# Unread TensorE products at the stages' ends and beginnings, block joints by semaphores alone, and the first layer's zero stores moved up

## The edit

TensorE gets products whose result nobody reads (`stay_awake`), into a free PSUM bank: 14 at unit 2 of `ffn(0)`, 10 at its end, 24 at the beginning of attention, 6 after the first key transposes, 3 after each of the first two query transposes, 8 at attention's end and 10 at the beginning of `ffn(1)`. The blocks of `ffn(0)` and of attention end without GpSimd's drain. In `ffn(0)` the zeros are stored after the second chunk instead of after the last, the third expert's raw weights come at chunk 3 instead of 4, the sixth's to eighth's right after the last chunk, and the first split parts are stored ahead of GpSimd's other work.

```diff
-                with nc.Block() as block:
+                with nc.Block(no_gpsimd_drain=f == 0) as block:
...
+                        def clear_routed():
+                            r_v = r_dram[f].rearrange("(z p r) d -> z p r d", z=8, p=P)
+                            for z in range(8):
+                                sp.dma_start(r_v[z], bcast_at(zero[:], 1, TOPK * ROWS // (8 * P))).then_inc(S["zeroed"], 16)
...
                             sp.dma_start(xn_v[:, TPB * c:TPB * (c + 1), 0:DIM], xn[:, c % XR, :, :]).then_inc(s_xns[c % XR], 16)
-                            if f == 0 and c in (0, 1, 4, 5, 6):
-                                raw_weights((0, 1, 4, 5, 6).index(c))
+                            if f == 0 and c in (0, 1, 3, 5, 6):
+                                raw_weights((0, 1, 3, 5, 6).index(c))
+                                if c == 1:
+                                    clear_routed()
                             if f == 1 and c < 2:
                                 load_parts(c)
-                        r_v = r_dram[f].rearrange("(z p r) d -> z p r d", z=8, p=P)
-                        for z in range(8):
-                            if f == 0 and z == 4:
-                                raw_weights(5)
-                            sp.dma_start(r_v[z], bcast_at(zero[:], 1, TOPK * ROWS // (8 * P))).then_inc(S["zeroed"], 16)
                         if f == 0:
-                            raw_weights(6)
-                            raw_weights(7)
+                            for i in range(5, NE):
+                                raw_weights(i)
+                        else:
+                            clear_routed()
...
+                        if f == 0:
+                            keep_parts(0)
                         pool.wait_ge(S["ms_made"], f + 1)
...
-                            if f == 0 and n in parted:
+                            if f == 0 and n in parted[1:]:
                                 keep_parts(parted.index(n))
...
+                        def stay_awake(bank, rhs, count):
+                            for _ in range(count):
+                                pe.matmul(ps[:, bank, :], sg_s[0][:, 0:P], rhs, start=True, stop=True)
...
+                        if f == 1:
+                            stay_awake(3, sg_s[0][:, 0:512], 10)
                         turn_x(0)
                         for n in range(UNITS + AHEAD + 1):
                             k, s = n % SEG, n // SEG
+                            if f == 0 and n == 2:
+                                stay_awake(PD, xt[0][:, 0:512], 14)
...
+                        if f == 0:
+                            stay_awake(0, sg_s[0][:, 0:512], 10)
...
-                with nc.Block() as block:
+                with nc.Block(no_gpsimd_drain=True) as block:
...
+                        def stay_awake(count):
+                            for _ in range(count):
+                                pe.matmul(ps[:, 0, :], sg_s[0][:, 0:P], sg_s[0][:, 0:512], start=True, stop=True)
...
                             mm.then_inc(A["q_turned"], 1)
+                            if b == 0 and i < 2:
+                                stay_awake(3)
...
                             mm.then_inc(A["k_turned"], 1)
+                            if b == 0:
+                                stay_awake(6)
...
+                        stay_awake(24)
                         turns({"turn_x": turn_x, "project": project, "turn_q": turn_q, "turn_k": turn_k,
...
+                        stay_awake(8)
```

More of the change, by code:

```diff
@@ L412, in _, with keep_parts @@
                             pool.tensor_tensor(rstd[:, tiles], stat[:, 6, tiles], neg_half[:, tiles], ALU.pow).then_inc(S["rstd_made"], 1)
+                        def keep_parts(i):
+                            e = PARTED[i]
+                            pool.wait_ge(S["w_split"], i + 1)
+                            for p in range(2):
+                                pool.dma_start(w_dram[e, p], ws[e % 2][p][:].bitcast(F32)).then_inc(s_wkept[e % 2], 16)
+                        if f == 0:
+                            keep_parts(0)
                         pool.wait_ge(S["ms_made"], f + 1)
@@ L420, in _ @@
                             pool.tensor_tensor(sd_s[1][:], sd_f[:], sd_s[0][:], ALU.subtract).then_inc(S["sd_split"], 1)
[L422 to L427, removed]
                         def low(n):
```

## What the kernel has to compute

```python
def _L0_attn_ref(x, w_qkv, w_proj, q_gain):
    qkv = ternary_linear(x, w_qkv)              # 16 query heads, 4 key heads, 8 wide
    q, k = (rms_norm(q), rms_norm(k))
    q = apply_rotary_emb(q, cos, sin)
    k = apply_rotary_emb(k, cos, sin)
    ...
    probs = jax.nn.softmax(causal scores, axis=-1)
    return ternary_linear(rms_norm(y), w_proj)

def _L0_ffn_ref(x, router_w, rg, ru, rd, sg, su, sd):
    ...                                         # router: best 2 of 8 experts for each row
    gate = jax.nn.silu(jnp.einsum('ech,ehi->eci', xg, rg))
    up = jnp.einsum('ech,ehi->eci', xg, ru)
    eout = jnp.einsum('eci,eih->ech', gate * up, rd)
    routed = jnp.zeros_like(xf).at[dispatch.reshape(-1)].add(contrib.reshape(-1, h))
    shared = jax.nn.silu(x @ sg) * (x @ su) @ sd
    return shared + SCALE * routed.reshape(b, s, h)

x = x + 0.5 * _L0_ffn_ref(_layernorm(x), ...)
x = x + _L0_attn_ref(_layernorm(x), ...)
x = x + 0.5 * _L0_ffn_ref(_layernorm(x), ...)
```

## Baseline

| | before |
|---|---|
| median of 3 runs | 998.93 us (997.95 to 1000.43) |
| the profiled execution's own time | 998.74 us |
| its span in the trace | 997.0 us |
| TensorE (PE) busy | 905.1 us, 91% |
| VectorE (DVE) / ScalarE (ACT) / GpSimd (POOL) busy | 69% / 57% / 44% |
| mean granted TensorE clock | 0.957 of full |

### Profiler output for the unedited kernel

One profiled execution on the slowest core, in us unless ns is written; L12 is line 12 of the kernel. 1 busy time (PEld: TensorE's weight loads), 2 busy tenths in 40 slices (PEclk: granted clock), 3 DMA queues, 4 the chain that ended last, 5 costly groups with the idle time before them and its releaser, 6 DMA issues. The chain is left out here.

```text
span 997.0 us, 16094 instructions
## 1 busy us (share of the span) xinstructions
PE 905.1 (91%) x5419; PEld 665.0 (67%) x5419; DVE 683.1 (69%) x1993; ACT 568.6 (57%) x957; POOL 435.0 (44%) x541
## 2 busy tenths in 40 slices
PE   3979799999993889999999999999879999999998
PEld 2656557999971555556565656565456765899985
DVE  5645688777677577777777777777143477677767
ACT  3655325666635257776768686856545522566652
POOL 2533006675324354555646464633323300777530
PEclk9989899999996579999999999999979999999999
DMA  8189601555060000000000000000041500255408
GB/s 247 59 288 371 215 9 43 153 195 171 27 182 1 1 2 2 2 3 2 2 2 2 2 2 2 2 2 2 1 160 43 179 6 4 51 174 187 159 25 255
DMA packets 83729, 80.62 MB, mean 81 GB/s; under 512 B 14400, under 2 KB 69440, under 8 KB 83648
## 3 DMA queue, kind: packets, MB, share of 16 engines
q1 hardware_dynamic: 74752, 55.08, 18.1%
q0 software_dynamic: 7424, 23.41, 7.0%
q10 hardware_dynamic: 1472, 1.12, 0.4%
HBM read 46.55 MB, written 32.77 MB: 80 GB/s over the span
## 5 line engine op out<-in xcount | busy, mean ns | idle before, releaser
L1503 DVE CUSTOM_DVE_ANT_0 a_unread<-ps,a_causal 128x128 bf16<-128x128 f32 (+3 forms) x512 | 232.1, 488 | 88.7 <-PE ps L1598 85.6
L527 ACT ACTIVATE silu<-ps 128x512 f32<-128x512 f32 (+1 forms) x256 | 132.3, 518 | 235.4 <-PE ps L1026 235.1
L839 DVE TENSOR_TENSOR h<-ps,silu 128x512 f32<-128x512 f32 (+1 forms) x256 | 151.0, 590 | 159.1 <-ACT silu L527 155.1
L1445 ACT ACTIVATE a_pm<-ps 128x1024 f32<-128x1024 f32 x160 | 163.5, 1026 | 60.7 <-PE ps L1617 59.1
L1598 PE MATMUL ps<-a_kt,a_qt 128*128 128x128 f32 (+3 forms) x512 | 162.0, 381 | 9.0 <-DVE a_negm L1503 6.2
L1598 PEld LDWEIGHTS ps<-a_kt,a_qt 128*128 128x128 f32 x512 | 87.0, 197 | 85.5 <-DVE a_negm L1503 56.4
L442 POOL DMA_INDIRECT first<-xn_rows,gidx x80 | 83.1, 1039 | 113.8 <-DVE gidx L797 90.0
L1370 POOL TENSOR_SCALAR_AFFINE_SELECT a_pm<-a_pm 128x512 f32<-128x512 f32 (+1 forms) x160 | 88.4, 565 | 95.5 <-ACT a_pm L1445 95.5
L1617 PE MATMUL ps<-a_qt,a_kt 128*128 128x128 f32 (+3 forms) x512 | 114.3, 335 | 3.2 <-DMA a_qt<-a_nmt 3.2
L455 POOL DMA_INDIRECT routed_rows<-second,sidx x80 | 79.9, 999 | 66.7 <-DVE second L861 45.4
L1631 PE MATMUL ps<-a_pm,a_v 128*32 128x512 f32 (+3 forms) x1024 | 95.9, 449 | 0.0
(11 more groups left out here) (252 smaller groups left out, 1761.1 us busy)
## 6 DMA issues: line engine op xcount, KB each, us to landing
routed_rows<-zero SPq DMA_DIRECT2D x16, 512.0 KB, 6.2
whi<-expert_parts SPq DMA_DIRECT2D x14, 512.0 KB
wlo<-expert_parts SPq DMA_DIRECT2D x14, 512.0 KB
expert_parts<-whi POOLq DMA_DIRECT2D x8, 768.0 KB, 6.1
expert_parts<-wlo POOLq DMA_DIRECT2D x8, 768.0 KB, 8.1
first<-routed_rows SPq DMA_DIRECT2D x20, 256.0 KB, 5.2
xn_rows<-xn SPq DMA_DIRECT2D x16, 256.0 KB, 2.4
whi<-expert_parts SPq DMA_DIRECT2D x14, 256.0 KB
```

What stands on the lines that cost most here:

```text
L527: act.activation(s_[:, n % 2, 0:width(n)], ps[:, 2 * (n % 2), 0:width(n)], ACT.Silu).then_inc(S["silu_made"], 1)
L839: dve.tensor_tensor(h_[:, n % SPLITS, 0:w], ps[:, 2 * (n % 2) + 1, 0:w], s_[:, n % 2, 0:w], ALU.mult)\
L1445: act.activation(pm[q % 2][:, c, :], ps[:, bank:bank + 2, :].rearrange("p b c -> p (b c)"), ACT.Exp, scale=SC).then_inc(A["exp_made"], 1)
L1503: last = dve.tensor_tensor_reduce(out=unread[:, m % 2, part], in0=ps[:, BX + m % 2, part], in1=causal[:, SEQ - keys:SEQ], scale=-1.0, scal ...
```

## Timing with the edit

The kernel now needs 2.8% less time.

| | before | after |
|---|---|---|
| median | 998.44 us (995.97 to 1000.43, 4 runs) | 970.22 us (970.15 to 972.42, 4 runs) |
| ratio, 95% interval | | 0.9724 (0.9698 to 0.975) |
| span in the trace | 997.0 us | 968.4 us |
| TensorE busy | 905.1 us, 91% | 908.3 us, 94% |
| mean granted TensorE clock | 0.957 | 0.989 |

What follows compares the result with a forecast made beforehand. TensorE, 91% busy, was taken to set the pace, with four stretches standing still or at half clock. Terms: 16 + 3.5 + 2.5 + 6 + 1.5 = 29.5 us saved, so about 970 us, range 961 to 982.

Steps and rivals of the forecast that it cites:

- The two waits of TensorE for weights in the first layer and what follows them: First layer, up to 110 us: most of the 5.52 and 6.51 us waits and following half-clock work go, about 16 us.
- a smaller wait at 90 us: First layer: a smaller TensorE wait expected to go with most of the two larger ones, within the 16 us.
- The argument: First layer: zeros sent about 20 us into the run, when transfers stand nearly empty until 45 us, not before late weights.
- strongest way to slower: First layer: early zeros delay row stores and third weights, 53 us wait grows some 12 us; about 1,005 us; slower 0.04.
- The joint of the first FFN and attention without GpSimd's drain: First joint: GpSimd restarts 8.21 us after its last work; without the drain some 3.5 us go, all on the path.
- Unread products (matmuls whose result nobody reads) at the start: Run's start, 24 to 26 us: products in TensorE's idle time remove the half clock, returning about 2.5 us.
- The clock in attention's beginning: After the first joint, 320 to 360 us: some 31 us of mostly half-clock work; VectorE then limits, 6 us taken.
- The second joint: Attention to last FFN: ten products may delay first transposes by 1 us and return 2.5, net 1.5 us.

## Review

### Why the prediction was right

The forecast was 970 us, the measurement 970.22. The main cause is that the first layer's zero stores, which clear the buffer for the experts' rows, no longer stand ahead of the experts' weights in SyncE's queue. With the zeros put back there the kernel took 982.55 us, 12.5 more by the ratios to the kernel before, and ScalarE again waited 9.40 us for weights.

Below, a lead is how much earlier a piece of work starts than in the trace of the kernel before, and a unit is one of the 128 pieces of an FFN, counted from 0. Leads come from one trace of each kernel.

- *The two waits of TensorE for weights in the first layer and what follows them, 16 us.* Measured 14.8: 11.4 us of lead between units 11 and 23, from the zeros, and 3.4 before, from taking the third expert's weights and the first store of split parts earlier. Putting these two back together cost 3.3 us at unit 11; they were not tried apart. About 1.2 us were lost again near 122 us, where the clock fell (0.57 between 122 and 126 us). The forecast kept a smaller wait at 90 us; what remained is 0.53 us.
- *Why the zeros' place matters.* The argument joined two things: they left the queue ahead of the weights, and they went where the transfers were idle. Only the first counts. With the zeros behind the eighth expert's weights, no earlier than before and with transfers at 367 to 398 GB/s, the kernel took 969.66 us. The forecast's strongest way to slower, that the early zeros hold up the row stores and the third expert's weights, did not come: these weights were issued at 37.12 us with the zeros early and at 37.02 with them late.
- *The joint of the first FFN and attention without GpSimd's drain, 3.5 us.* Measured 3.8: with the drain back, GpSimd started 8.21 us after its last work instead of 4.42, and the first maximum of attention came 3.8 us later than in the changed kernel. That kernel took 976.96 us; most of the rest of its delay lies at later falls of the clock. At the joint of attention and the last FFN the drain costs nothing that shows (VectorE idle for 0.32 us with it, 0.40 without).
- *Unread products (matmuls whose result nobody reads) at the start, 2.5 us.* Measured 2.3 at unit 3; without the products that lead was -0.1.
- *The clock in attention's beginning, 6 us.* The trace gave 5.6 us there beyond the joint's 3.8, but the forecast put it all down to the products, and that holds only in part. With all products left out (977.20 us) the stretch from the first FFN's unit 127 to attention's first reciprocal still won 6.4 us, 2.6 beyond the joint; with the products in and the drain back it won 5.4; with both, 9.4; the kernel before has neither. So some 2.4 us come with either part alone (without the products the half clock after the joint lasted 20 us, where it lasted 30 before), and the products add 3.0 to a short joint. The products remove the half clock of the first 28 us after the joint (granted clock 1.00 from 292 to 320 us; without them 0.50 from 305 to 315). They do not prevent the fall at 320 us, where TensorE waits for VectorE's maxima (granted clock 0.53 from 320 to 330 us). This later fall lasted 13.7 us in one run and 20.5 in another whose code there is the same.
- *The second joint, net 1.5 us.* Measured 1.1 at the beginning of the last FFN: its ten products held the first transposes back by 1.4 us, and the half clock of the next 10 us (0.53 between 730 and 735 us before) went. Without the products this stretch lost 0.4.
- *Not in the sum:* 1.6 us came near the end of attention, where the kernel before had a fall of the clock (0.66 between 700 and 705 us). Kernels with the same code there have it or lack it, so it is more likely chance than the change. That the total met the forecast so closely is thus in part luck: 1.6 us of it, less the 1.2 lost at 122 us.

The Trainium skill, page "TensorE: Matmul & The Clock Gate", section "HAM oscillation — how this bites in real kernels", tells of waits that put the array back to half rate, so that the next work starts cold. The trace before agrees: after TensorE had stood for 14.0 us at the first joint, some 30 us ran at 0.50.

Left open: which of attention's first 36 unread products matter, and why the clock's later falls come in some runs and not in others. Neither was tried.

### What to carry to other kernels

Look at what stands ahead of a late load in its queue, not only at how full the transfers are: 4 MB of stores that are awaited only much later cost 12.5 us ahead of weights and nothing that shows behind them. When one engine resumes long after its last work at a block's end while the others stood ready, ask what that engine must finish there; here it was worth 3.8 us. Unread products paid where TensorE would stand still just ahead of dense work (1.5 to 3.0 us a place by the leads of one trace without any of them). The fall at 320 us, where another engine held TensorE, they did not prevent; whether products placed there would is not shown.

### What the hardware showed beside that

- The same idle time did not always cost the clock. TensorE waited 2.04 us for VectorE before the same list products in both kernels; after it the next gate product took 0.63 us in the kernel after, at half clock, and 0.39 in the kernel before. Timelines before, then after:

```profile
138.93 0.75 PE L996 MATMUL ps<-second,first 128*128 128x80 bf16 x16 [2.04 <-DVE first L785]
139.51 0.48 PE L1026 MATMUL ps<-xt_hi,sg_hi 128*128 128x512 f32 x1
139.82 0.39 PE L1026 MATMUL ps<-xt_lo,sg_hi 128*128 128x512 f32 x1
```

```profile
121.74 0.75 PE L1007 MATMUL ps<-second,first 128*128 128x80 bf16 x16 [2.04 <-DVE first L791]
122.32 0.56 PE L1037 MATMUL ps<-xt_hi,sg_hi 128*128 128x512 f32 x1
122.67 0.63 PE L1037 MATMUL ps<-xt_lo,sg_hi 128*128 128x512 f32 x1
```

- VectorE's split of the second expert's weights took 4.16 us in the kernel after and 1.74 before. In the kernel after it meets GpSimd's subtraction of 2.39 us, and 1.74 + 2.39 = 4.13; before, that subtraction took 2.37 us and had ended first. So it was VectorE that waited, though the profile has it start 0.15 us earlier. Timeline after:

```profile
43.01 4.16 DVE L910 TENSOR_TENSOR wlo<-wraw,whi 128x1536 fp32r<-128x1536 f32 x1
...
43.16 2.39 POOL L433 TENSOR_TENSOR sd_lo<-sd_f,sd_hi 128x1024 fp32r<-128x1024 f32 x1
```

The Trainium skill, page "SBUF — State Buffer", section "SBUF: two separate sides", calls the port pair that VectorE (with two SBUF inputs) and GpSimd share an exclusive lock held for a whole instruction; the sum above agrees. The lead shrank by 2.4 us there (3.6 at unit 8, 1.1 at unit 9), a cost of the new order of weights and stores, which still left 3.4 us of gain.
